# A graph attention layer: VectorE in place of ScalarE and a product of ones for the finished sums

**Profiler page.** The page is one execution under the profiler, slowest core; times in us unless marked ns, Lnnn a source line. Parts: engine busy times, 40 slices in busy tenths (PEclk is TensorE's granted clock), DMA queues, the critical chain, the costliest instruction groups (busy, mean ns, idle before and its releaser), DMA issues.

```text
span 1377.7 us, 26634 instructions
## 1 busy us (share of the span) xinstructions
PE 1297.1 (94%) x8027; PEld 1157.9 (84%) x8027; DVE 974.1 (71%) x2950; ACT 729.4 (53%) x1972; POOL 807.3 (59%) x749
## 2 busy tenths in 40 slices
PE   5689999999969999999999999999999999999973
PEld 4568888888859999899999999999999999999962
DVE  4497777777747777777777777767777777777763
ACT  2345555555535555555655555555555555555540
POOL 1123222222275677677777777777777777777542
PEclk9799999999989999999999999999999999999995
DMA  6769888888763344444444444444445444444310
GB/s 160 215 213 325 307 304 305 305 304 305 289 201 108 95 105 111 101 115 110 115 117 116 118 114 120 121 118 119 119 119 126 116 121 127 113 124 121 92 53 25
DMA packets 97231, 216.69 MB, mean 157 GB/s; under 512 B 31469, under 2 KB 35201, under 8 KB 97056
## 3 DMA queue, kind: packets, MB, share of 16 engines
q1 hardware_dynamic: 68672, 145.63, 33.1%
q0 software_dynamic: 28416, 69.35, 19.8%
HBM read 145.17 MB, written 77.90 MB: 162 GB/s over the span
## 4 chain that ended last, share of the span: by engine, by line
PE 91%; DVE 4%; DMA 3%; issue 1%; ACT 0%; POOL 0%; SPq 0%; POOLq 0%; DVEq 0%; ACTq 0%
PE bank L953 50%; PE bank L933 22%; PE bank L945 7%; PE bank L965 6%; PE bank L978 2%; PE bank L962 2%; DMA xT<-xt_dram 2%; DVE y L667 1%; PE bank L1022 1%; DVE y L681 1%; PE bank L990 1%; DVE at L653 1%; DMA rows_in<-xrows_dram,slot 1%; DMA bias<-bs_dram 1%; PE bank L984 0%
## 5 line engine op out<-in xcount | busy, mean ns | idle before, releaser
L403 POOL DMA_INDIRECT rows_in<-xrows_dram,slot x392 | 413.7, 1055 | 119.9 <-issue 94.6
L933 PE MATMUL bank<-w_y,xT 128*128 128x256 f32 x1568 | 345.9, 384 | 35.2 <-DMA xT<-xt_dram 15.9
L933 PEld LDWEIGHTS bank<-w_y,xT 128*128 128x128 f32 x1568 | 301.0, 193 | 79.7 <-DMA xT<-xt_dram 19.2
L953 PE MATMUL bank<-w_kv,sd 128*128 128x512 f32 x1176 | 341.2, 426 | 0.0
L419 POOL DMA_INDIRECT out_dram<-area,where x196 | 237.8, 1213 | 69.7 <-issue 44.4
L396 POOL TENSOR_TENSOR rstd<-var,half 128x4 f32<-128x4 f32 x98 | 99.0, 1010 | 283.4 <-DVE var L675 283.4
L953 PEld LDWEIGHTS bank<-w_kv,sd 128*128 128x128 f32 x1176 | 222.2, 190 | 45.1
L481 ACT ACTIVATE square<-y 128x256 f32<-128x256 f32 x392 | 159.7, 408 | 182.0 <-DVE var L675 79.1
L667 DVE TENSOR_TENSOR y<-bank,bias 128x512 f32<-128x512 f32 x196 | 135.2, 690 | 103.3 <-PE bank L933 98.8
L506 ACT COPY kv<-bank 128x512 f32<-128x512 f32 x196 | 115.1, 587 | 158.0 <-PE bank L953 156.2
L953 PE MATMUL bank<-w_q,sd 128*128 128x264 f32 x1176 | 191.3, 298 | 0.0
(11 more groups left out here) (117 smaller groups left out, 1528.3 us busy)
## 6 DMA issues: line engine op xcount, KB each, us to landing
xT<-xt_dram SPq DMA_DIRECT2D x98, 512.0 KB, 3.7
out_dram<-y SPq DMA_DIRECT2D x98, 512.0 KB, 3.4
eT<-et_dram SPq DMA_DIRECT2D x98, 256.0 KB, 2.9
dst_all<-dst_row_dram SPq DMA_DIRECT2D x49, 256.0 KB
rows_in<-xrows_dram,slot POOLq DMA_INDIRECT x392
bounds<-total SPq DMA_DIRECT2D x196, 0.1 KB
bounds<-peak SPq DMA_DIRECT2D x196, 0.1 KB
out_dram<-area,where POOLq DMA_INDIRECT x196, 2.4
```

Source lines behind the costliest of these rows:

```text
L403: nc.gpsimd.indirect_dma_start(out=rows_in[:, t % RIN, i, :], out_offset=None, in_=xrows, in_offset=bass.IndirectOffsetOnAxis(ap=slot[:, t ...
L933: ins = nc.tensor.matmul(node_bank(u, b)[:, i * D:(i + 1) * D], xT[:, u % RX, c, 2 * b + i, :], w_y[:, c, :], start=(c == 0), stop=(c == K ...
L953: ins = nc.tensor.matmul(to, rows[a][:, c * P:(c + 1) * P], weights[b][:, c, :], start=(first and n == 0), stop=(last and n == len(terms) ...
```

**Starting point.**

| | us |
|---|---|
| median of 3 runs (lowest, highest) | 1380.74 (1380.36, 1380.94) |
| the profiled execution | 1379.87 |
| its span, first to last instruction | 1377.7 |
| PE busy | 1297.1 |
| DVE busy | 974.1 |
| ACT busy | 729.4 |
| POOL busy | 807.3 |

**Computes.**

```python
q = x @ Wq + bq; k = x @ Wk + bk; v = x @ Wv + bv; e = edge_attr @ We
alpha = einsum('ehc,ehc->eh', q[dst], k[src] + e) / sqrt(32)
ea = exp(alpha - segment_max(alpha, dst)[dst])
alpha = ea / (segment_sum(ea, dst)[dst] + 1e-16)
out = segment_sum((v[src] + e) * alpha[:, :, None], dst) + (x @ Ws + bs)
result = layernorm(x + out)
```

**Change tried.** DVE takes the finished sums out of PSUM and adds their bias as it does so; the ones product of `aggregate` and ACT's `copy_z` are gone. The bias stands in a tensor `bias_z` of its own, in all 128 partitions, and the tensors of the remaining ones product are shorter by 256 columns. The waits of `copy_z` go with it to DVE's queue, where `collect` stands between `low` and `compare`.

```diff
-        bias_all = sb("bias_all", [P, Q + D])
-        bias3 = sb("bias3", [P, Q + D], BF16)
+        bias_all = sb("bias_all", [P, Q])
+        bias3 = sb("bias3", [P, Q], BF16)
+        bias_z = sb("bias_z", [P, D])
...
-            def copy_z(t):
-                if not is_tile(t):
-                    return
-                g, j = divmod(t, EG)
-                act.wait_ge(z_mm, t + 1)
-                over(act, rows_ready, t - 2 * EG + 1)
-                if j == 0:
-                    over(act, bound_out[g % 2], g // 2 * 16 * BOUND_DMAS)
-                nc.scalar.copy(z_sb[:, t % (2 * EG), :], z_b[:, 0:D]).then_inc(z_copied, 1)
...
-                copy_z(s - LAG)
...
-                    then(nc.vector.tensor_tensor(bias_all[:, Q:], bias[:, 3 * D:], bias[:, D:2 * D], ALU.add))
+                    then(nc.vector.tensor_tensor(bias_z[:], bias[:, 3 * D:], bias[:, D:2 * D], ALU.add))
...
+            def collect(t):
+                if is_tile(t):
+                    g, j = divmod(t, EG)
+                    dve.wait_ge(z_mm, t + 1)
+                    over(dve, rows_ready, t - 2 * EG + 1)
+                    if j == 0:
+                        over(dve, bound_out[g % 2], g // 2 * 16 * BOUND_DMAS)
+                    nc.vector.tensor_tensor(z_sb[:, t % (2 * EG), :], z_b[:, 0:D], bias_z[:], ALU.add).then_inc(z_copied, 1)
...
                 low(s + 1)
+                collect(s - LAG)
                 compare(s)
...
-                nc.tensor.matmul(z_b[:, 0:D], ones[:], bias3[:, Q:], start=False, stop=False)
```

More of the change, by code:

```diff
@@ L156, in build @@
         b_tmp = spare[:, KC * D:KC * D + D]
-        part = [spare[:, i * (Q + D) // 2:(i + 1) * (Q + D) // 2].bitcast(BF16) for i in range(2)]
+        part = [spare[:, i * Q // 2:(i + 1) * Q // 2].bitcast(BF16) for i in range(2)]
         target = area[0:EG * H, 0:EDGE_GROUPS * P].bitcast(I32).rearrange("p (g e) -> p g e", e=P)
```

**After the run.** Change in run time: -1.5%.

The changed kernel took 1361.66 us (median of 4 runs, 1357.54 to 1363.59) against 1380.84 us before (4 runs, 1380.36 to 1382.05): a ratio of 0.985, with 0.983 to 0.987 as its 95% interval. The forecast was 1359, its own range 1357.5 to 1361. In a later set of runs the same kernel took 1356.10 us (5 runs, 1354.36 to 1361.01) against 1379.82; the median of all nine is 1360.05. The profiled execution took 1360.05 us, its span is 1357.9.

A forecast was written before the change was run, and what follows sets the result against it. PE was taken to bound the edge phase. 1379.87 - 23.0 (PE) + 1.2 (moved store) + 0.3 (tail) = 1358.4 us, or 1359 against the median of the runs; own range 1357.5 to 1361.

The forecast's parts named there:

- PE's term: PE's queue in the edge phase: 196 ones products removed at 0.117 us each, 23.0 us gained (21.6 to 23.5).
- Rival 2: PE gains less, as the next product's weight load needs the removed product's place: 19.6 us gained, 1362 us; chance 0.08.
- ACT's copy: 196 copies of 0.37 us removed from ACT, 73 us, worth nothing while PE bounds.
- DVE's waits: DVE's waits for PE before den (L781) and run (L750), each predicted to shrink by some 0.9 us.
- DVE's sum: 196 sums from PSUM added to DVE: 414 ns each, moving what follows by 0.34 us (bounds 0.27 and 0.60).
- The new wait: collect waits for z_mm on DVE, PE for z_copied: costs nothing, about 0.5 us remain before PE's next w_s product.
- The moved store: low_e 0.34 us later delays SP's z-rows store, for which peak waits: 1.2 us given back, 3.7 if landing follows issue.
- the loop: Rival 1: low_e, SP, store, peak, low, PE's turn takes PE's place; 3.7 us given back, 1362, or 1367; chance 0.15.
- held by something else that keeps time with PE: Why the store's landing would not follow its issue: a store issued 1.9 us later had not made peak later.
- The tail: Last eight slots, copy on the path: DVE's 0.41 us for ACT's 0.37, 0.3 us given back.
- Two collects and two slots shorter by 0.24 fit into each: DVE's two waits for PE per group, 1.69 and 2.05 us, absorb two sums (0.68) and the shorter slots.
- rival 3: Slower: the store loop, with landing or DVE's work late by over 0.82 us; 1399 us at 1.2 us late; chance 0.04.

The follow-up runs named there:

- dve_only: Changed kernel with the ones product put back on PE and a bias of zeros in DVE's sum; 1383.54 us, ratio 1.002.
- ones_only: Kernel before the change without its ones product, ACT's copy kept, bias of the finished sums left out; 1359.40 us, ratio 0.986.
- after_again: The changed kernel run and profiled once more, nothing altered; 1356.10 us, ratio 0.984.
- sem_before: Kernel before the change, z-rows store given its own semaphore, so peak waits for the eight small stores alone; 1380.71 us, ratio 1.001.
- sem_after: Changed kernel, z-rows store given its own semaphore, so peak waits for the eight small stores alone; 1357.44 us, ratio 0.984.
- rows_first: Changed kernel with the z-rows store issued ahead of the eight small stores instead of behind them; 1367.52 us, ratio 0.991.
- stores_early: sem_after with the small stores issued as soon as their data is there, no longer behind low_e; 1354.91 us, ratio 0.982.
- lowe_first: Changed kernel with low_e ahead of collect in the one slot of a group whose low_e releases SP; 1356.42 us, ratio 0.983.
- collect_twice: Changed kernel with DVE's sum made twice, first into a spare tile; 1394.14 us, ratio 1.011.
- twice_early: stores_early with DVE's sum made twice as well; 1364.29 us, ratio 0.989.
- queries_too: stores_early plus the same exchange for the queries: their ones product and ACT's copy go, DVE adds the bias; 1334.84 us, ratio 0.968.

**Why the prediction was right, point by point.**

*PE's term* was the step that mattered, and it held, a little short: 23.0 us predicted at 0.117 us a product (0.11 to 0.12). Measured are 19.107 - 18.616 = 0.491 us a group, 0.123 a tile, 24.1 us for 196: just over the upper bound. The rows gave 0.11 and 0.12 with two decimals; over the whole edge phase of before the mean distance from L962 to the next start is 0.119 us, and the 0.91 us from the first w_s product to L965, less the 0.79 that six matmuls take after, give 0.12. Rival 2 (L964's weight load needs the place) is out.

*ACT's copy* was costed at nothing, and this held. It can look otherwise, since DVE's area (L718) waited for ACT's kv once in a group before and hardly does so after: 26.1 us of such waits in the span against 5.2. Timeline of before, ACT and DVE:

```profile
710.73 0.59 ACT L506 COPY kv<-bank 128x512 f32<-128x512 f32 x1 [1.23 <-PE bank L953]
...
711.35 0.42 DVE L718 TENSOR_TENSOR area<-kv 128x256 f32<-128x256 f32 x1 [0.46 <-ACT kv L506]
```

But ACT, too, had waited before this kv, 1.23 us, for PE. Without the copy (dve_only) kv ends where it did before, 4.79 us behind the start of PE's turn L991; in ones_only, where the copy stays, it ends at 4.67, as in after. What shortens DVE's wait there is that DVE itself comes later by its sum (0.46 us before, 0.13 in dve_only), and the shorter slot.

*DVE's waits* were predicted to shrink by some 0.9 us each, and this missed: 1.19 before den, 0.51 before run. Left out was this third wait, which took up 0.43 us a group, (26.1 - 5.2) / 49. That explains the wait before run: 0.92 us less was predicted (two sums and two shorter slots), and 0.92 - 0.43 = 0.49. The wait before den is taken up below.

*DVE's sum* was costed at 414 ns and 0.34 us of delay: 408 ns, and low_e ends 0.33 us later (3.36 us behind den before, 3.69 after, on the median of the groups). The 62 cycles more that the Trainium skill's table gives a VectorE operation with its source in PSUM (VectorE: DVE Perf Modes, section on the TRN2 errata) don't show in this form either: 408 ns out of PSUM, 414 in SBUF. Nor does that table of the Trainium skill call ScalarE the cheaper reader of PSUM in so many words, as the prediction has it; it gives ScalarE fewer cycles out of PSUM than out of SBUF.

*The new wait* costs nothing in the stage, as predicted: PE's waits for area appear only in the tail.

*The moved store.* 1.2 us was taken, between 1 us (the landing stays) and 3.7 (it follows). The stage of after is 1.4 us longer than that of ones_only, and cutting the loop gains 1.6 to 1.8. The size and the place (PE before L945, released by low) were right, and so was the reason, so far: the z-rows store is issued 0.30 us later and lands 0.08 us later (by the semaphore events, 10.79 and 10.87 us behind den, on the mean of 41 groups). Two profiles of the same kernel differ by more than that (10.72 in after_again). The small stores of sem_before and sem_after moved by 1.5 us for 0.3 of issue, so there is a step, and the z-rows store stood behind the step already before: its packets begin 9.9 us behind den in before and in after.

What lies at the step can be read from the DMA packets in the traces. Between 8.0 and 9.1 us behind den some 14 packets of 4 KB a group, of the queue of POOL's gathers, begin; they last 1.2 us or more in the median of each kernel, where most such packets take 0.16 us. In the group of after shown above this is the time from 709.85 to 711.10 us, DMA queues of after (packets, MB, share of the time of 16 engines):

```profile
q0 software_dynamic: 21, 0.09, 123.4%
```

The 21 packets that begin in these 1.25 us take more than all the time that 16 DMA engines have in it, 1.2 us each, and no packet of the stores' queue begins. In the usual group of sem_before the packets of all eight small stores begin ahead of the step, in sem_after 24 packets of 4 bytes, those of the last small store, come behind it, in rows_first 72. So "held by something else that keeps time with PE" fits the gathers of POOL; that they are the cause is not shown, since no run moved them.

The prediction read the rule of the Trainium skill that each DMA engine takes turns between its queues (DMA: Bandwidth & Descriptors, section on queues, rings and completion order) as a landing that follows its issue. The step does not bear that reading out; it does not speak against turns as such, if one turn can last 1.2 us.

*The tail*: 0.3 predicted. 49.4 against 48.9 in the profiles, and 1.1 more than before in dve_only; sem_after, stores_early and lowe_first, with the same sum in it, have 48.1 to 48.5. It is within what the profiles scatter.

*Where the prediction's reasoning failed.* "Two collects and two slots shorter by 0.24 fit into each [wait], so what comes late does not pile up" treats the waits before den and before run as slack of the same kind, and rival 3 put the point from which the loop decides at 0.82 us. In fact peak meets the store between the two, and while the store sets peak's start, only the wait before den is slack. It went from 1.76 to 0.57: 0.68 for two sums, 0.24 for the shorter slots, and 0.30 for the longer wait at peak, 1.22 in all. This left 0.57, and collect_twice used it up with one more sum in each tile: rival 3's outcome, slower than before, with two sums ahead of low_e, 0.68 us, and not above 0.82. The other profile of the changed kernel, after_again, has 0.72 us left before den. The forecast came out since the change stopped just short of this point, not since the margin was what I had read: that much was luck.

*The sum.* That the first median came within 3 us of 1359 says little on the small terms, since two sets of runs of the same kernel differ by 5.6 us; it is the stage, 21.5 us shorter, that bears out 23.0 - 1.2. Two steps of its arithmetic are off by rounding: 196 x 0.117 is 22.9, and rival 2 comes to 1363.

**What to carry to other kernels.**

Cost a short product between matmuls by how far it moves the next start, and check it by the distance of the neighbours with and without it; its own duration (0.28 us here for 0.12) says little. Before an idle engine takes work over, look for the loop through a DMA that the engine closes: its slack is the wait for the bounding engine in that loop alone, not the sum of the engine's waits, and when the work has used that up, the excess comes out in every group (0.66 us in collect_twice). If the loop is what is short, issue its stores when their data is there, and the same engine takes more work at the same pace (18.614 us a group in twice_early).

**What I had not expected of the hardware.**

- Eight stores of 0.1 KB, issued 0.3 us later, landed 1.5 us later (9.1 to 10.65 us behind den), while a larger store behind them moved by 0.1 us. The landing went by a step and not by the issue, and at the step lie 4 KB packets of gathers that last 1.2 us and more instead of 0.16.
- A sum of 128x256 on VectorE takes 408 ns with its source in PSUM and 414 ns for the product in SBUF; q's sum of 128x264 out of PSUM takes 419 ns.
- TensorE ran without a gap beside a VectorE that was 91% busy (queries_too), but stood idle for 14 us and lost some 29 of 860 (0.66 us in each group of 19.3) beside one that was 85% busy (collect_twice): the share of busy time told nothing of which.
